# One VectorE maximum for both query tiles of a key chunk

### What does this kernel compute?

```python
c_q, c_kv = h_t @ W_DQ + b_DQ, h_t @ W_DKV + b_DKV          # 128 -> 32
q = concat([c_q @ W_UQ + b_UQ, c_q @ W_QR + b_QR])          # per head 128 + 32
k = concat([c_kv @ W_UK + b_UK, h_t @ W_KR + b_KR])
v = c_kv @ W_UV + b_UV
attn = softmax(einsum('bhsd,bhtd->bhst', q, k) / sqrt(160))
x = layernorm(x + (attn @ v) @ W_O + b_O)
x = layernorm(x + (silu(x @ wg.T) * (x @ wu.T)) @ wd.T)
```

### What was edited?

For the pieces that are handled inside the loop of steps from the fifth piece of the second head on, VectorE waits for both pieces of a key chunk and reduces both banks of `mscore` in one instruction with two output columns; it then counts two in `piece_max`. The eight maxima of the first head and the first four of the second head stay as they were, and so does TensorE's code.

```diff
+            def maxima_of_chunk(n):
+
+                hd, k = divmod(n, HP)
+                c = k // TT
+
+                dve.wait_ge(piece_ok, n + TT)
+                nc.vector.reduce_max(mx_part[:, head_tiles(hd), c], mscore[:, :].rearrange("p (t k) -> p t k", t=TT),
+                                     AX.X).then_inc(piece_max, TT)
+
@@ -528,8 +537,8 @@
                     later = [n for n in pieces if n >= (hd + 2) * HP]
-                    for n in pieces[:len(pieces) - len(later)]:
-                        maximum(n)
+                    for n in pieces[:len(pieces) - len(later):TT]:
+                        maxima_of_chunk(n)
                     head_maxima(hd + 1)
...
                     shifts_lo(hd + 1)
-                    for n in later:
-                        maximum(n)
+                    for n in later[::TT]:
+                        maxima_of_chunk(n)
                 else:
...
-                    for n in pieces:
-                        maximum(n)
+                    for n in pieces[::TT]:
+                        maxima_of_chunk(n)
```

### What did one profiled run look like?

The page is one execution under the profiler, slowest core; times in us unless marked ns, Lnnn a source line. Parts: engine busy times, 40 slices in busy tenths (PEclk is TensorE's granted clock), DMA queues, the critical chain, the costliest instruction groups (busy, mean ns, idle before and its releaser), DMA issues.

```text
span 129.2 us, 1988 instructions; the slowest of 8 cores (126.0 to 129.2 us)
## 1 busy us (share of the span) xinstructions
PE 115.8 (90%) x744; PEld 76.2 (59%) x744; DVE 67.0 (52%) x181; ACT 53.4 (41%) x80; POOL 14.9 (12%) x29
## 2 busy tenths in 40 slices
PE   6329999988999999999999999999999999985950
PEld 1303546586666677666677666677766767642940
DVE  5000346987767845775786586568356002055251
ACT  2303447167145444454443445444354455711300
POOL 3007275800001001001000100100000000002011
PEclk9999999999999999999999999999999999999596
DMA  3899500000000000000000000000000000000001
GB/s 81 110 291 380 196 0 0 0 5 0 0 3 0 0 5 0 0 0 0 5 3 0 0 5 0 0 0 0 0 5 0 0 0 5 0 0 3 0 0 41
DMA packets 2588, 3.67 MB, mean 28 GB/s; under 512 B 785, under 2 KB 1618, under 8 KB 2579
## 3 DMA queue, kind: packets, MB, share of 16 engines
q1 hardware_dynamic: 1896, 3.21, 8.9%
q10 hardware_dynamic: 683, 0.34, 0.9%
HBM read 3.18 MB, written 0.13 MB: 26 GB/s over the span
## 4 chain that ended last, share of the span: by engine, by line
PE 78%; issue 7%; DMA 6%; DVE 4%; ACT 1%; POOLq 1%; POOL 1%; SPq 0%; DVEq 0%
PE ctx_ps L676 25%; PE score L663 15%; PE score L664 12%; PE mscore L628 12%; DMA xT_sb<-in_xT 6%; PE score L583 5%; PE misc L684 3%; PE misc L590 2%; DVE mx_part L403 2%; PE misc L635 1%; PE ctx_ps L695 1%; PE ctx_ps L602 1%; POOLq L78 1%; PE score L684 1%; POOL rstd L305 1%
## 5 line engine op out<-in xcount | busy, mean ns | idle before, releaser
L403 DVE TENSOR_REDUCE mx_part<-mscore 128x1 f32<-128x512 f32 x64 | 41.5, 686 | 25.6 <-PE mscore L628 25.3
L375 ACT ACTIVATE p_f<-score 128x1024 f32<-128x1024 f32 x32 | 32.8, 1025 | 27.7 <-PE score L664 27.7
L663 PE MATMUL score<-q_hl,k_hi 128*128 128x256 f32 x128 | 34.4, 302 | 0.5 <-ACT q_hm L360 0.5
L676 PE MATMUL ctx_ps<-p_f,vals 128*64 128x256 f32 x256 | 34.5, 391 | 0.0
L664 PE MATMUL score<-q_hm,k_lo 66*128 66x256 f32 x128 | 31.9, 282 | 0.0
L663 PEld LDWEIGHTS score<-q_hl,k_hi 128*128 128x128 f32 x128 | 24.3, 190 | 6.9 <-issue 4.1
L628 PE MATMUL mscore<-k_hi,q_hh 128*128 128x512 f32 x64 | 24.2, 447 | 0.5 <-DVE mx_part L403 0.4
L664 PEld LDWEIGHTS score<-q_hm,k_lo 66*128 66x128 f32 x128 | 24.4, 191 | 0.1
L676 PEld LDWEIGHTS ctx_ps<-p_f,vals 128*64 128x64 f32 x256 | 15.6, 136 | 14.3 <-issue 8.6
L628 PEld LDWEIGHTS mscore<-k_hi,q_hh 128*128 128x128 f32 x64 | 10.8, 197 | 3.9 <-issue 3.3
L445 DVE RECIPROCAL rden<-misc 128x1 f32<-128x1 f32 x14 | 1.6, 158 | 14.9 <-PE misc L684 14.9
(11 more groups left out here) (103 smaller groups left out, 87.1 us busy)
## 6 DMA issues: line engine op xcount, KB each, us to landing
xT_sb<-in_xT SPq DMA_DIRECT2D x4, 256.0 KB, 8.1
vw_sb<-in_vw SPq DMA_DIRECT2D x1, 900.0 KB, 7.8
wint<-in_ffw SPq DMA_DIRECT2D x1, 576.0 KB, 8.9
qw_sb<-in_qw ACTq DMA_DIRECT2D x1, 264.0 KB, 4.0
resid<-in_x SPq DMA_DIRECT2D x1, 128.0 KB, 7.3
out<-resid SPq DMA_DIRECT2D x2, 64.0 KB, 1.6
wq_parts<-wq_lo SPq DMA_DIRECT2D x1, 82.5 KB
latw_sb<-in_latw SPq DMA_DIRECT2D x1, 81.5 KB, 3.1
```

Source lines behind the costliest of these rows:

```text
L375: nc.scalar.activation(p_f[g % NP][:, :], score[g % 2][:, :], ACT.Exp, scale=SCALE).then_inc(pf_ok, 1)
L403: nc.vector.reduce_max(mx_part[:, hd * TT + t, c:c + 1], bank(4 + n % 2), AX.X).then_inc(piece_max, 1)
L663: nc.tensor.matmul(o, k_hi2[:, kt], q_hl[:, head_cols(hd)], start=True, stop=False)
L676: last = nc.tensor.matmul(ctx_ps[half:half + FEAT, 0:T], vals[:, A * s + a, :], p_f[g % NP][:, a * T:(a + 1) * T], start=(s == 0 and a < 2 ...
```

### How fast was the old version?

| what | before |
|---|---|
| time, median of 3 runs | 136.39 us (130.72 to 137.46) |
| profiled execution, its own time | 130.96 us |
| its span on the slowest core | 129.2 us (cores 126.0 to 129.2) |
| PE busy | 115.8 us, 90% |
| DVE busy | 67.0 us, 52%, 181 instructions |
| ACT busy | 53.4 us, 41% |
| chain that ended last | PE 78%, issue 7%, DMA 6%, DVE 4% |

### Faster or slower?

The kernel now needs 1.7% more time.

| what | before | after |
|---|---|---|
| time, median of 4 runs | 133.57 us (130.72 to 137.46) | 132.94 us (132.83 to 136.62) |
| ratio of undisturbed runs | | 1.0166, 95% interval 1.0136 to 1.0195 |
| profiled execution | 130.96 us, span 129.2 us | 132.83 us, span 131.0 us |
| DVE instructions, busy | 181, 67.0 us | 155, 65.4 us |
| PE busy | 115.8 us | 116.6 us |

The kernel became 1.7% slower, although VectorE has 26 instructions and 1.6 us of work less.

A forecast was written before the change was run, and what follows sets the result against it. The prediction took TensorE to bound the kernel where the change acts, with VectorE's maxima hidden beside it. Nothing mid-span and +0.75 us once in the burst moved the median of 136.39 us by 0.7 to 137.0 us, range 131.0 to 138.2.

The forecast's parts named there:

- hides behind TensorE everywhere but in the burst: Mid-span, the paired maximum ends about 0.15 us later than now, within 0.9 us of slack, and costs nothing.
- the burst at the end of the second head: Last two maxima pairs of the second head, four score pieces back to back: no slack, TensorE already waits for VectorE.
- 1.23 us for 1024 elements: VectorE's merged maximum over two banks: estimated 0.16 us + 1016 x 1.05 ns, against 1.29 us for the pair.
- The rival in which the reduction over two banks runs at half rate: Each of 26 merged maxima takes 2.3 us: 9 us more, 146 us; slower by over 2% had chance 0.18.
- the sum of +0.75 us for the burst: End of second head: both banks come free together, contraction moves from 33.30 to near 34.05, +0.75 us once, never regained.
- The chain: In the burst: maxima 30.25 to 31.5, piece waits 0.5 us, its pair ends 33.45, next pieces 33.5, contraction near 34.05.
- Slower by about half a per cent, within 2%: Whole kernel: median 136.39 us moved by 0.7 us to 137.0 us; within 2% had chance 0.77.

### Why was the prediction right about the place and wrong about the size?

**The place.** The prediction said that the paired maximum hides behind TensorE everywhere but in the burst at the end of the second head, where four score pieces come back to back. Right: with the three pairs of the burst alone put back to one instruction per bank the kernel took 130.44 us against 130.69 us before, and with these three alone paired 132.88 us. From the burst's first piece to the end of its span, a core whose clock holds needs 98.1 us before the change, 98.0 to 98.1 us with the burst put back, and 99.3 us with the burst alone paired or with the whole change. So three of 26 instructions make the whole slowdown.

**The instruction.** 1.23 us for 1024 elements was the estimate; the trace has 1226 ns, x26. The rival in which the reduction over two banks runs at half rate did not come. The Trainium skill, "VectorE: DVE Perf Modes", section "The perf-mode tier table", gives a reduction one rate from PSUM, with no faster mode; the trace agrees: 512 more elements cost 1226 - 687 = 539 ns, 1.05 ns each.

**The size of the wait.** The step that failed first is the sum of +0.75 us for the burst. The wait cost 1.25 us on every core (3.8 us before, 5.0 us after, from the burst's first piece to the contraction with the values behind it). The chain was right, its hand-offs were too short: the prediction let the next piece start as the maxima ended or 0.05 us behind, and measured are 0.15 us (30.67 to 30.82, 32.85 to 33.00); it let the maxima start 0.7 us after the first of the two pieces, and measured are 0.8 us. Two rounds with 0.2 us too little in each make most of the missing 0.5 us; the rest is the step from the last pieces to the contraction, 0.62 to 0.67 us where the clock holds until then, against 0.55 us.

**The term that was missing.** The prediction summed waits at an unchanged clock. The main cause of the measured 1.7% is that TensorE waits in the burst for both banks at once, 1.25 us on every core, and that behind this wait its granted clock falls to 0.50 on six of eight cores, for another 1.5 us. With matmuls put into the two waits and everything else as after the change, the contraction still came 5.0 us after the first piece, and the clock stayed at 1.00 there on all eight cores. That kernel took 130.46 us, no more than before, since the other fall of the clock, near the end, was gone from it too. Both terms are on the slowest core, 2.7 us in all; in the profiled executions 0.9 us of it was hidden, as the slowest core after came to the burst that much earlier, 0.35 us of it by an input that landed earlier. The Trainium skill, "TensorE: Matmul & The Clock Gate", section "Part 1: The HAM clock gate", has the array at 1.2 GHz unless activity releases it to 2.4 GHz, judged by a window that runs freely and does not start with the kernel. The trace agrees with the two levels (0.50 and 1.00), and a free-running window would fit that one and the same wait cost cores 0, 1, 3, 4, 6 and 7 their clock and cores 2 and 5 not; no run here varied that by itself.

**Where the wait comes from.** Two banks that TensorE and VectorE use in turn overlap writing and reading only if each is freed by itself. With one instruction per bank kept, and TensorE alone made to wait for both banks, the contraction came 4.5 us after the first piece: 0.75 of the 1.25 us is the lost rotation, and 0.5 us the later start of an instruction that must wait for both pieces, less the little that it is shorter.

**The forecast as such.** Slower by about half a per cent, within 2%, was the call; the time moved that way, by two and a half to three times as much. The median of 137.0 us that was forecast stood on 136.39 us, the middle of three runs of before of which two lay over 136 us; the measured 132.94 us is 4.1 us lower and inside the range of 131.0 to 138.2 us because the range took in the whole spread of the runs, and not because the sum was right. On cores with the same fall near the end, the rise of 2.7 us was 1.25 us of wait, of which 0.75 us had been counted, and 1.5 us of clock, which had not been thought of, although in the kernel before the granted clock already falls on six of eight cores near the end, behind the idle of the normalisation (on the slowest core TensorE was busy for 0.04 us of the microsecond from 117, and the clock was at 0.50 from 120 on).

### What carries over to other kernels?

Before merging the reads of two rotating PSUM banks into one instruction, find the densest burst of writes to them, not the average stage: where writes follow faster than one read takes, the merge turns overlap into turn-taking, and here three merged reads in one burst outweighed 23 harmless ones. Count each round with its hand-offs (here 0.15 us from reader to writer and 0.8 us from the first write to the merged read). A new wait of TensorE's is also to be priced with the clock behind it, core by core, and matmuls on data that nobody reads can keep the clock where the wait itself can't go.

### What did the runs show that had not been expected?

The clock fell behind a stretch in which TensorE was not silent: 0.47, 0.52 and 0.00 us of work in three microseconds, two pieces among them. Each such fall costs the same 1.5 us, behind the burst (99.35 to 100.85 us) and in the feed-forward part near the end (98.1 to 99.6 us). A shorter wait trips it too: with TensorE made to wait for both banks and one instruction per bank (rounds of 1.95 us) five cores of eight fell, with the pair (2.19 us) six of eight after the change and seven of eight with only the burst paired. One execution of each does not show that it falls less often. And with the wait filled, the fall near the end was gone from all eight cores of the profiled execution, against six that had it before and two to four in each of the other traces; what ties the two together stays open.
